# Cross attention on one core: the V projection moved ahead of Q's, the roots ahead of the remainders on GpSimd, and K's parts sent ahead of Q's

## The chip, the cores and the metric

One core of one Trainium2 chip. The time is the device time of one execution in microseconds (us); lower is better. The kernel is written by hand: each engine has its own queue of instructions in program order, and waits on semaphores are written out.

## The reference

```python
def _ada_ln(x, c, W_ss, b_ss):
    h = (x - mean(x)) / sqrt(var(x) + EPS)
    ss = silu(c) @ W_ss + b_ss
    scale, bias = split(ss, 2, axis=-1)
    return (1.0 + scale)[:, None, :] * h + bias[:, None, :]

xq  = _ada_ln(x_q,  t_vec, Wss_q,  bss_q)       # x: 128 x 64 x 128, float32
xkv = _ada_ln(x_kv, t_vec, Wss_kv, bss_kv)      # context: 128 x 64 x 128, float32
q  = (xq @ Wq + bq).reshape(B, 64, 16, 8)       # 16 heads of 8
kv = (xkv @ Wkv + bkv).reshape(B, 64, 2, 16, 8)
k, v = kv[:, :, 0], kv[:, :, 1]
scores = einsum('bqhd,bkhd->bhqk', q, k) / sqrt(8)
attn = softmax(scores)
out = einsum('bhqk,bkhd->bqhd', attn, v).reshape(B, 64, 128)
return x_q + (out @ Wp + bp)
```

## The kernel before, in words

The 128 batches are cut into 16 groups of eight (GB), 512 rows each. A software pipeline runs in steps t = -3 to 17. Step t does four things at once, for four groups: the means, variances and normalised inputs of group t+3 ("norm"), the projections of group t+2 and the preparation of their parts ("prep"), the row maxima of the scores of group t ("maxima", head pairs j = 0 to 7), and the attention itself (scores again, exponential, product with V) of groups t-1 and t-2, three slots behind. A step has eight slots, and each slot has one head pair of each of the last two. Steps 2 to 13 are those in which all of prep and the output side run (`prep and late`); in 2 to 12 norm runs too.

Q and K are each split in three bfloat16 parts: the high part, the middle part of the remainder, and the low part. In the names: `first` (ScalarE, line 477) writes the high part, `rest` (GpSimd, line 389) the remainder `qk_res`, `middle` (ScalarE, line 482) the middle part, `last_part` (GpSimd, lines 398 and 405) the low part. i = 1 is K, i = 0 is Q. K's parts are laid out per head pair half into `kspread`: parts 0 and 1 by VectorE (`spread`, line 668, two copies of 64 partitions each), part 2 by GpSimd (line 405, two subtractions of 64 partitions each). SyncE then sends three, two and one copies of each part into the stacks KS and QS (lines 303 and 311).

What each queue does in a step, in order, as far as the change touches it:

- TensorE: scores of slots 0 and 1 (tile T, line 830), transposes of the normalised x (line 900), transpose of the maxima (line 919), values 0 (tile O, line 844), maxima 0 (tile S, line 861), projection of K (bank C, line 930), maxima 1, projection of Q (bank A, line 940), values 1, scores 2, maxima 2, values 2, scores 3, values 3, scores 4, maxima 3 and 4, values 4, scores 5, projection of V (bank A, line 969), maxima 5, scores 6, values 5, transposes of the output (line 1004), maxima 6, values 6, scores 7, values 7, maxima 7, transposes of the normalised context (line 900), output projection (bank A, line 1031).
- VectorE: scale of x (line 647), means, maximum 0 (line 675), bias of K (line 656), maximum 1, bias of Q, `spread(0)`, maximum 2, `divide(0)`, maximum 3, `spread(1)`, maximum 4, `divide(1)` (lines 683 and 687), maximum 5, scale of the output (line 776), maxima 6 and 7, scale of the context, row statistics.
- ScalarE: exponential 0 (line 469), copy of the transposed maxima (line 524), exponential 1, `first(1)`, exponential 2, `first(0)`, exponential 3, `middle(1)`, exponential 4, `middle(0)`, exponential 5, four copies of V into VB (line 489), exponential 6, normalised context and x (line 457, four instructions each), exponential 7, copy of the output projection (line 560).
- GpSimd: `rest(1)`, `rest(0)`, the reciprocal roots `root_links` (lines 355 to 362), `last_part(1)`, `last_part(0)`, split of the maxima (lines 426 and 428), residual sum Y (line 435), XB (line 443).
- SyncE: the transposed maxima into QS (line 316), output, inputs of group t+4, then the parts K0, Q0, K1, Q1, K2, Q2.

Scores of slot 3 belong to head pair 0 of a new group, and TensorE waits there for the transfer of the maxima (`m_in`).

Of the kernel before, what the change touches and what calls it, by code (L numbers as in the profile page):

```python
# [5 lines left out]
def cross_attention_kernel(  # L6
# [52 lines left out]
    B, L, H = x.shape  # L59
# [15 lines left out]
    AROWS = SROWS + 4  # L75
    LINKS = 4
    RING = 4
    LAG = 3
    HC = DH + 1
    VC = 2 * HC  # L80
# [7 lines left out]
    with ctx:  # L88
# [46 lines left out]

        QS = [sb(f"QS{i}", [P, HP, COLS], bf16) for i in range(RING)]
        KS = [sb(f"KS{i}", [P, HP, GB, 2 * L], bf16) for i in range(RING)]
        VB = [sb(f"VB{i}", [P, GB, HP, VC]) for i in range(RING)]

        nmax = sb("nmax", [P, 2, HP, NP])  # L140
        nmax_b = sb("nmax_b", [P, 2, 2, HP * NP], bf16)
# [118 lines left out]
        def _(sp):  # L260
# [29 lines left out]
            def step(t, ring, load, norm, prep, maxima, early, late):  # L290
                def load_inputs():

                    sp.wait_ge(bstat_ready[0], t + 4)
                    sp.dma_start(C[:, ring], c_g[t + 4]).then_inc(c_in, 16)
                    sp.dma_start(X[:, ring], x_g[t + 4]).then_inc(x_in, 16)

                def k_stack(part):

                    if prep:
                        sp.wait_ge((kspread_ready[0], kspread_ready[1], lo_ready[1])[part], t + 3)  # L300
                        for term in range(TERMS):
                            if K_TERMS[term] == part:
                                sp.dma_start(KS[(ring + 2) % RING][term:SROWS:TERMS, :, :, :],
                                             kspread[:, part, :, :, :]).then_inc(k_in[part], 16)

                def q_stack(part):
                    if prep:
                        sp.wait_ge((hi_ready, mid_ready, lo_ready)[part][0], t + 3)
                        for term in range(TERMS):
                            if Q_TERMS[term] == part:  # L310
                                sp.dma_start(QS[(ring + 2) % RING][term:SROWS:TERMS, :, :],
                                             parts[:, 0, part, :]).then_inc(q_in[part], 16)
                if early:

                    sp.wait_ge(mT_ready, t)
                    sp.dma_start(QS[(ring - 1) % RING][SROWS:AROWS, :, :], nmaxT[:, :]).then_inc(m_in, 16)

                if since(t, 3):
                    sp.wait_ge(y_ready, t - 2)
                    sp.dma_start(o_g[t - 3], Y[:, :, :]).then_inc(y_out, 16)  # L320
                if load:
                    load_inputs()
                k_stack(0)
                q_stack(0)
                k_stack(1)
                q_stack(1)
                k_stack(2)
                q_stack(2)

            steps(sp, step)  # L330
            for k in range(2):
# [6 lines left out]
        def _(pool):  # L338
# [39 lines left out]
            clear_values(2)  # L378
            root_links(1)
            clear_values(3)  # L380

            def step(t, ring, load, norm, prep, maxima, early, late):
                def rest(i):
# [24 lines left out]
                                pool.wait_ge((lo_upper, lo_ready[1])[h2], t + 3)  # L408


                rest(1)
                rest(0)
                if norm and maxima:
                    root_links(t + 3)
                last_part(1)
                last_part(0)
                if t == -2:
                    root_links(2)
                if maxima:

                    pool.wait_ge(max_done[HP - 1], t + 1)
                    if early:
                        pool.wait_ge(mT_done, t)
                    each = nmax[:, :, :, :].rearrange("p h j n -> p h (j n)")
                    ones = unit[:, :].rearrange("p (h c) -> p h c", h=2)
                    nc.gpsimd.tensor_tensor(nmax_b[:, :, 0, :], each, ones, ALU.mult).then_inc(nmax_hi, 1)  # L426
                    pool.wait_ge(nmax_hi, t + 1)
                    nc.gpsimd.tensor_tensor(nmax_b[:, :, 1, :], each, nmax_b[:, :, 0, :],
                                            ALU.subtract).then_inc(nmax_lo, 1)
                if late and t <= GROUPS:  # L430
                    pool.wait_ge(yp_copied, t - 1)
                    pool.wait_ge(xb_ready, t - 1)
                    if since(t, 3):
                        pool.wait_ge(y_out, 16 * (t - 2))
                    nc.gpsimd.tensor_tensor(Y[:, :, :], YP[:, :, :], XB[:, (ring - 2) % RING],  # L435
                                            ALU.add).then_inc(y_ready, 1)
# [13 lines left out]
        def _(act):  # L450
# [20 lines left out]
            def step(t, ring, load, norm, prep, maxima, early, late):  # L471
# [12 lines left out]
                def v_operand(b):  # L484

                    v_src = A_ps[:, :].rearrange("p (n hp h2 d) -> p n hp h2 d", n=NP, hp=HP, h2=2)
                    v_dst = VB[new][:, :, :, :].rearrange("p (n b) hp c -> p n b hp c", b=2)
                    for h2 in range(2):
                        ins = nc.scalar.activation(  # L489
                            v_dst[64 * h2:64 * h2 + 64, :, b, :, h2 * HC:h2 * HC + DH],  # L490
                            v_src[64 * b:64 * b + 64, :, :, h2, :], ACT.Copy)
                    if b:
                        ins.then_inc(v_ready, 1)

                def exp_of_slot(slot):
                    g, j, behind = attended(t, slot)
# [27 lines left out]
                    nc.scalar.activation(nmaxT[:, :], A_ps[:, 0:P // 2].bitcast(bf16),  # L524
                                         ACT.Copy).then_inc(mT_ready, 1)
                exp_of_slot(1)
                if prep:
                    first(1)
                exp_of_slot(2)
                if prep:  # L530
                    first(0)
                if t == -1:
                    normalised_c()
                exp_of_slot(3)
                if prep:
                    middle(1)
                exp_of_slot(4)
                if prep:
                    middle(0)
                if t == -1:  # L540
                    normalised_x()
                exp_of_slot(5)
                if prep:
                    act.wait_ge(v_done, t + 3)
                    if not since(t, -1):
                        act.wait_ge(vb_ready, 2 * RING)
                    if late:
                        act.wait_ge(pv_done[HP - 1], t - 1)
                    v_operand(0)
                    v_operand(1)  # L550
                exp_of_slot(6)
                if norm and maxima:
                    normalised_c()
                    normalised_x()
                exp_of_slot(7)
                if late and t <= GROUPS:
                    act.wait_ge(yp_done, t - 1)
                    if since(t, 3):
# [7 lines left out]
        def _(dve):  # L566
# [74 lines left out]
            def step(t, ring, load, norm, prep, maxima, early, late):  # L641
# [17 lines left out]
                def spread(part, ready, g):  # L659

                    dve.wait_ge(ready[1], g + 1)
                    if since(g, 1):
                        dve.wait_ge(k_in[part], 16 * K_TERMS.count(part) * g)
                    if part == 0 and late:
                        dve.wait_ge(st_done[HP - 1], t - 1)
                    for h2 in range(2):
                        p = slice(64 * h2, 64 * h2 + 64)
                        ins = nc.vector.tensor_copy(kspread[p, part, :, h2, :], by_batch(parts[p, 1, part, :]))  # L668
# [85 lines left out]
                if prep and not maxima:  # L754
                    spread(0, hi_ready, t + 2)
                    biased(A_ps, 0, q_done, q_ready)
                    scaled(t + 3, C_ps, cT[:, (t + 1) % 2, :], 2, cT_done, v_done, 2, cT_ready)
                elif prep:
                    biased(A_ps, 0, q_done, q_ready)
                    spread(0, hi_ready, t + 2)  # L760
                maximum_of_slot(2)
                if late:
# [4 lines left out]
                maximum_of_slot(4)  # L767
                if late:
                    divide(1)
                maximum_of_slot(5)  # L770
                if late:

# [16 lines left out]
        def _(pe):  # L789
# [45 lines left out]
            def values(g, ring, j, prev):  # L835
# [5 lines left out]
                for n in range(NP):  # L841
                    at = (n * 4 + j % 4) * VC
                    for b in range(2):
                        ins = nc.tensor.matmul(O_ps[half][64 * b:64 * b + 64, at:at + VC],  # L844
                                               E[:, j % 2, (2 * n + b) * L:(2 * n + b + 1) * L],
                                               VB[ring][:, 2 * n + b, j, :], start=True, stop=True)
                ins.then_inc(pv_done[j], 1)

            def step(t, ring, load, norm, prep, maxima, early, late):
# [74 lines left out]
                if prep:  # L924
# [3 lines left out]
                    if late:  # L928
                        pe.wait_ge(xT_ready, t + 3)
                    nc.tensor.matmul(C_ps[:, :], wk_r[:, :], cT[:, t % 2, :], start=True, stop=True).then_inc(k_done, 1)  # L930
                maxima_of_slot(1)
                if prep:
                    pe.wait_ge(xT_ready, t + 3)
                    if early:
                        pe.wait_ge(mT_ready, t)
                    elif since(t, -1):
                        pe.wait_ge(v_ready, t + 2)
                    else:
                        pe.wait_ge(fb_ready, 1)
                    nc.tensor.matmul(A_ps[:, :], wq_r[:, :], xT[:, :], start=True, stop=True).then_inc(q_done, 1)  # L940
                if prep and not maxima:
                    occupied(t, 4)
                    pe.wait_ge(cn_ready, t + 4)
# [20 lines left out]
                if prep:  # L964
                    if not maxima:
                        occupied(t, 3)
                    pe.wait_ge(q_ready, t + 3)
                    for n in range(NP):
                        ins = nc.tensor.matmul(A_ps[:, n * H:(n + 1) * H], cT[:, t % 2, n * P:(n + 1) * P],  # L969
                                               wkv[:, H:2 * H], start=True, stop=True)  # L970
                    ins.then_inc(v_done, 1)
                maxima_of_slot(5)
                scores_of_slot(6)
                values_of_slot(5)
# [45 lines left out]
                if late:  # L1020
                    pe.wait_ge(ot_ready, t - 1)
                    if prep:
                        pe.wait_ge(v_ready, t + 3)
                    elif early:
                        pe.wait_ge(mT_ready, t)
                    else:
# [36 lines left out]
```

## Time and profile before

| | us |
|---|---|
| three runs: median (lowest to highest) | 306.08 (305.59 to 310.84) |
| the profiled execution: its own time | 305.26 |
| its span, first to last instruction | 303.5 |
| busy: TensorE | 269.9 (89%) |
| busy: VectorE | 228.9 (75%) |
| busy: ScalarE | 194.2 (64%) |
| busy: GpSimd | 183.9 (61%) |
| DMA queue of the kernel's transfers, share of 16 engines | 71.9% |

The span is a start of some 60 us, then steps of equal length, then a tail in which nothing is prepared any more. The busy share is an average over these, and a TensorE that waits for a weight load or a bank inside a group of matmuls counts as busy.

### The profile page before, as it was taken

Reading aid. Unit: us, or ns where it says so; the run is one execution under the profiler, and the core shown is the slowest. Engines: PE = TensorE matmul, PEld = TensorE weight load, DVE = VectorE, ACT = ScalarE, POOL = GpSimd, SP = SyncE. Lnnn points to the kernel's source line nnn. Section 1 sums busy time; section 2 is a strip of 40 time slices with the busy share of each in tenths; the row PEclk is TensorE's granted clock in tenths of the full one; section 3 lists DMA queues with packets and bytes.
Section 4 is the critical chain, followed back from the end, with each engine's and each line's share of the span. In section 5 each row is a group of like instructions: output and inputs, shape, how many; then the busy total and the mean of one; then the engine's idle time right before and its main releaser. Section 6 shows DMA issues by size and latency. Waiting matters only on the chain.

```text
span 303.5 us, 13840 instructions
## 1 busy us (share of the span) xinstructions
PE 269.9 (89%) x5771; PEld 205.6 (68%) x5771; DVE 228.9 (75%) x609; ACT 194.2 (64%) x417; POOL 183.9 (61%) x232
## 2 busy tenths in 40 slices
PE   5974599989898999999999999899999998999995
PEld 2631344476868686858686877768686867888673
DVE  7875597689788888888888979797978778657113
ACT  2463647295858586867777786958595865553540
POOL 7849659663848585858576776767676764320210
PEclk9999599999999999999999999999999999999999
DMA  6749989994979888888978797969693949410102
GB/s 170 203 50 201 224 234 240 220 213 118 230 192 211 188 218 213 191 211 198 202 216 194 207 201 196 223 185 235 161 250 86 237 112 239 112 31 14 41 4 69
DMA packets 57309, 52.66 MB, mean 174 GB/s; under 512 B 7072, under 2 KB 44832, under 8 KB 57248
## 3 DMA queue, kind: packets, MB, share of 16 engines
q1 hardware_dynamic: 57248, 51.79, 71.9%
q8 instruction: 45, 0.74, 1.1%
q14 instruction: 16, 0.13, 0.2%
HBM read 9.05 MB, written 4.19 MB: 44 GB/s over the span
## 4 chain that ended last, share of the span: by engine, by line
PE 47%; ACT 22%; DVE 15%; issue 7%; DMA 4%; SPq 2%; POOL 1%; DVEq 0%; ACTq 0%; POOLq 0%
ACT XN L457 12%; PE O L844 10%; PE T L830 7%; ACT VB L489 5%; PE bankC L930 5%; PE bankA L940 5%; PE bankA L969 5%; ACT E L469 4%; PE S L861 4%; DVE kspread L668 4%; DVE nmax L675 3%; PE bankC L900 3%; PE O L801 3%; DVE xT L647 3%; DMA KS<-kspread 2%
## 5 line engine op out<-in xcount | busy, mean ns | idle before, releaser
L469 ACT ACTIVATE E<-T 128x512 f32<-128x512 f32 x128 | 75.6, 593 | 39.5 <-PE T L830 31.6
L675 DVE TENSOR_REDUCE nmax<-S 128x8 f32<-128x512 f32 x128 | 87.2, 685 | 18.0 <-PE S L861 16.9
L844 PE MATMUL O<-VB,E 128*64 128x18 f32 x2048 | 80.8, 211 | 5.5 <-DVE ON L687 4.5
L844 PEld LDWEIGHTS O<-VB,E 128*64 128x64 f32 x2048 | 71.7, 138 | 19.3 <-issue 18.1
L389 POOL TENSOR_TENSOR qk_res<-qk,parts 128x512 f32<-128x512 f32 x32 | 37.2, 1163 | 43.9 <-ACT parts L477 43.9
L830 PE MATMUL T<-QS,KS 100*64 100x64 bf16 x2048 | 55.4, 197 | 1.6 <-ACT E L469 0.5
L861 PE MATMUL S<-KS,QS 96*64 96x128 bf16 x1024 | 50.9, 223 | 0.8 <-DVE nmax L675 0.7
L830 PEld LDWEIGHTS T<-QS,KS 100*64 100x64 bf16 x2048 | 44.3, 112 | 8.8 <-issue 3.9
L861 PEld LDWEIGHTS S<-KS,QS 96*64 96x64 bf16 x1024 | 34.3, 109 | 19.0 <-issue 16.2
L477 ACT ACTIVATE parts<-qk 128x512 bf16<-128x512 f32 x32 | 20.0, 626 | 34.2 <-DVE qk L656 34.2
L405 POOL TENSOR_TENSOR kspread<-qk_res,parts 64x512 bf16<-64x512 f32 x32 | 37.0, 1156 | 2.7 <-DMA KS<-kspread 1.0
L668 DVE COPY kspread<-parts 64x512 bf16<-64x512 bf16 x64 | 29.6, 462 | 8.6 <-DMA KS<-kspread 3.2
L435 POOL TENSOR_TENSOR Y<-YP,XB 128x512 f32<-128x512 f32 x15 | 19.1, 1271 | 28.1 <-ACT YP L560 28.1
L457 ACT ACTIVATE XN<-C,shift,rstd 128x128 f32<-128x128 f32 x64 | 26.2, 481 | 8.8 <-POOL shift L362 8.8
L489 ACT ACTIVATE VB<-bankA 64x256 f32<-64x256 f32 x64 | 25.5, 398 | 8.1 <-PE bankA L969 7.6
L900 PE MATMUL bankC<-ident,XN 128*128 128x128 f32 x112 | 18.7, 290 | 12.3 <-ACT XN L457 12.3
L801 PE MATMUL O<-ident_b 128*128 128x512 bf16 x83 | 25.2, 429 | 1.9 <-POOL ident_b L343 1.9
L359 POOL TENSOR_TENSOR rstd<-var_eps,minus_half 128x8 f32<-128x8 f32 x16 | 26.4, 1652 | 0.0
L457 ACT ACTIVATE XN<-X,shift,rstd 128x128 f32<-128x128 f32 x64 | 26.1, 480 | 0.0
L900 PEld LDWEIGHTS bankC<-ident,XN 128*128 128x128 f32 x112 | 12.3, 143 | 16.1 <-ACT XN L457 14.9
L426 POOL TENSOR_TENSOR nmax_b<-nmax,unit 128x64 bf16<-128x64 f32 x16 | 5.1, 320 | 27.5 <-DVE nmax L675 27.5
L482 ACT ACTIVATE parts<-qk_res 128x512 bf16<-128x512 f32 x32 | 20.1, 631 | 1.6 <-POOL qk_res L389 1.6
(91 smaller groups left out, 368.5 us busy)
## 6 DMA issues: line engine op xcount, KB each, us to landing
KS<-kspread SPq DMA_DIRECT2D x96, 256.0 KB, 5.1
QS<-parts SPq DMA_DIRECT2D x96, 128.0 KB, 4.3
C<-in_ctx_dram SPq DMA_DIRECT2D x16, 256.0 KB, 3.7
X<-in_x_dram SPq DMA_DIRECT2D x16, 256.0 KB, 4.2
out_dram<-Y SPq DMA_DIRECT2D x15, 256.0 KB, 3.0
QS<-nmaxT SPq DMA_DIRECT2D x16, 32.0 KB
KS<-head_ones SPq DMA_DIRECT2D x4, 64.0 KB
out_dram<-Y SPq DMA_DIRECT2D x2, 128.0 KB, 1.9
```

Source lines behind the costliest of these rows:

```text
L389: nc.gpsimd.tensor_tensor(qk_res[:, i, :], qk[:, i, :], parts[:, i, 0, :], ALU.subtract).then_inc(res_ready[i], 1)
L405: nc.gpsimd.tensor_tensor(kspread[p, 2, :, h2, :], by_batch(qk_res[p, 1, :]), by_batch(parts[p, 1, 1, :]), ALU.subtract).then_inc((lo_uppe ...
L457: ins = nc.scalar.activation(XN[:, n0 + n, :], inputs[:, ring, n, :], ACT.Identity, bias=shift[:, ring, n0 + n:n0 + n + 1], scale=rstd[:, ...
L469: nc.scalar.activation(E[:, j % 2, :], T_ps[j % 2][:, :], ACT.Exp, scale=SCALE).then_inc(exp_done[j], 1)
L489: ins = nc.scalar.activation(v_dst[64 * h2:64 * h2 + 64, :, b, :, h2 * HC:h2 * HC + DH], v_src[64 * b:64 * b + 64, :, :, h2, :], ACT.Copy)
L668: ins = nc.vector.tensor_copy(kspread[p, part, :, h2, :], by_batch(parts[p, 1, part, :]))
L675: nc.vector.tensor_reduce(nmax[:, :, j, :].rearrange("p h n -> p n h"), S_ps[j % 2][:, :].rearrange("p (n h k) -> p n h k", n=NP, h=2), AX ...
L801: nc.tensor.matmul(bank[:, :], ident_b[:, :], ident_b[:, :].unsqueeze(1).to_broadcast([P, 4, P]), start=True, stop=True)
L830: ins = nc.tensor.matmul(T_ps[j % 2][64 * h2:64 * h2 + 64, b * L:(b + 1) * L], KS[ring][0:AROWS, j, b, h2 * L:(h2 + 1) * L], QS[ring][0:AR ...
L844: ins = nc.tensor.matmul(O_ps[half][64 * b:64 * b + 64, at:at + VC], E[:, j % 2, (2 * n + b) * L:(2 * n + b + 1) * L], VB[ring][:, 2 * n + ...
L861: ins = nc.tensor.matmul(S_ps[j % 2][64 * b:64 * b + 64, n * 2 * L:(n + 1) * 2 * L], QS[ring][0:SROWS, j, c:c + L], KS[ring][0:SROWS, j, 2 ...
L900: ins = nc.tensor.transpose(bank[:, n * P:(n + 1) * P], XN[:, n0 + n, :], ident[:, :])
```

## The change

On steps 2 to 13 the order of work changes; earlier and later steps keep theirs. A fifth V buffer is added (VB 0 to 4, filled with its constants at the start), and the wait ahead of the copies into it names the group that used it three steps ago.

- TensorE: the projection of V stands where Q's stood (behind K's and maxima 1), and waits for the copy of the maxima; Q's stands where V's stood (behind scores 5), and waits for V's copies.
- ScalarE: exponential 1, `first(1)`, V's copies, exponentials 2 and 3, `middle(1)`, exponential 4, normalised context, exponential 5, `first(0)`, exponential 6, normalised x, `middle(0)`, exponential 7.
- VectorE: Q's bias stands behind `divide(1)`; `spread(0)` no longer waits for the scores of the stack's last user, SyncE does.
- GpSimd: roots, `rest(1)`, `last_part(1)`, `rest(0)`, split of the maxima, `last_part(0)`, Y, XB.
- SyncE: all of K's parts, then all of Q's.

```diff
@@ SyncE, step @@
+                if prep and late:
+                    sp.wait_ge(st_done[HP - 1], t - 1)
+                    for part in range(3):
+                        k_stack(part)
+                    for part in range(3):
+                        q_stack(part)
+                else:
+                    for part in range(3):
+                        k_stack(part)
+                        q_stack(part)
@@ GpSimd @@
             clear_values(3)
+            clear_values(4)
...
+                steady = prep and late
+                if steady:
+                    if norm:
+                        root_links(t + 3)
+                    rest(1)
+                    last_part(1)
+                    rest(0)
+                else:
+                    rest(1)
+                    rest(0)
+                    if norm and maxima:
+                        root_links(t + 3)
+                    last_part(1)
+                    last_part(0)
...
+                if steady:
+                    last_part(0)
@@ ScalarE @@
+                def values_copied():
+                    act.wait_ge(v_done, t + 3)
+                    if t + 2 < VRING:
+                        act.wait_ge(vb_ready, 2 * (t + 3))
+                    if since(t, 3):
+                        act.wait_ge(pv_done[HP - 1], t - 2)
+                    v_operand(0)
+                    v_operand(1)
...
+                if prep and late:
                     first(1)
+                    values_copied()
+                    exp_of_slot(2)
+                    exp_of_slot(3)
+                    middle(1)
+                    exp_of_slot(4)
+                    if norm:
+                        normalised_c()
+                    exp_of_slot(5)
                     first(0)
+                    exp_of_slot(6)
+                    if norm:
+                        normalised_x()
                     middle(0)
+                    exp_of_slot(7)
@@ VectorE @@
-                    if part == 0 and late:
-                        dve.wait_ge(st_done[HP - 1], t - 1)
...
-                    biased(A_ps, 0, q_done, q_ready)
+                    if not late:
+                        biased(A_ps, 0, q_done, q_ready)
                     spread(0, hi_ready, t + 2)
...
                     divide(1)
+                if prep and late:
+                    biased(A_ps, 0, q_done, q_ready)
                 maximum_of_slot(5)
@@ TensorE @@
+                def queries():
                     pe.wait_ge(xT_ready, t + 3)
+                    if late:
+                        pe.wait_ge(v_ready, t + 3)
...
+                def value_rows():
+                    if late:
+                        pe.wait_ge(mT_ready, t)
+                    else:
+                        pe.wait_ge(q_ready, t + 3)
...
+                maxima_of_slot(1)
+                if prep and late:
+                    value_rows()
+                elif prep:
+                    queries()
...
+                    if late:
+                        queries()
+                    else:
+                        value_rows()
...
                     if prep:
-                        pe.wait_ge(v_ready, t + 3)
+                        pe.wait_ge(q_ready, t + 3)
```

## Rows read from the trace of the kernel before

**Rows 1.** Stretches: one step (busy us of each engine, count, granted clock, DMA share, GB/s)

```profile
147.20:163.00 15.80, 14.70 (x358) 11.88 (x359) 13.30 (x39) 11.94 (x27) 11.02 (x13) 1.00 0.87 211
```

**Rows 2.** Timeline, TensorE weight loads (start, us, engine, line; idle before and releaser)

```profile
163.47 0.33 PEld L830 LDWEIGHTS T<-QS,KS 100*64 100x64 bf16 x16 [0.21 <-ACT E L469]
...
171.34 0.58 PEld L844 LDWEIGHTS O<-VB,E 128*64 128x64 f32 x16 [0.50 <-issue]
...
177.25 0.42 PEld L900 LDWEIGHTS bankC<-ident,XN 128*128 128x128 f32 x4 [0.63 <-ACT XN L457]
...
179.27 0.33 PEld L830 LDWEIGHTS T<-QS,KS 100*64 100x64 bf16 x16 [0.21 <-ACT E L469]
```

**Rows 3.** Timeline, TensorE matmuls of the same step

```profile
169.64 0.65 PE L844 MATMUL O<-VB,E 128*64 128x18 f32 x16
...
170.36 0.64 PE L861 MATMUL S<-KS,QS 96*64 96x128 bf16 x16
...
172.22 1.16 PE L969 MATMUL bankA<-wkv,cT 128*128 128x128 f32 x8
...
182.72 1.13 PE L940 MATMUL bankA<-xT,wq_r 128*128 128x512 f32 x2
```

**Rows 4.** Timeline, ScalarE in the same step

```profile
170.42 0.63 ACT L482 ACTIVATE parts<-qk_res 128x512 bf16<-128x512 f32 x1
170.94 0.60 ACT L469 ACTIVATE E<-T 128x512 f32<-128x512 f32 x1
...
173.41 1.63 ACT L489 ACTIVATE VB<-bankA 64x256 f32<-64x256 f32 x4 [0.49 <-PE bankA L969]
...
175.07 0.60 ACT L469 ACTIVATE E<-T 128x512 f32<-128x512 f32 x1
...
175.56 1.63 ACT L457 ACTIVATE XN<-C,shift,rstd 128x128 f32<-128x128 f32 x4
...
177.10 1.63 ACT L457 ACTIVATE XN<-X,shift,rstd 128x128 f32<-128x128 f32 x4
...
178.64 0.58 ACT L469 ACTIVATE E<-T 128x512 f32<-128x512 f32 x1
...
183.20 0.63 ACT L477 ACTIVATE parts<-qk 128x512 bf16<-128x512 f32 x1 [1.57 <-DVE qk L656]
```

**Rows 5.** Timeline, VectorE in the same step

```profile
171.74 0.58 DVE L668 COPY kspread<-parts 64x512 bf16<-64x512 bf16 x2
...
172.35 0.69 DVE L675 TENSOR_REDUCE nmax<-S 128x8 f32<-128x512 f32 x1
...
173.79 0.69 DVE L675 TENSOR_REDUCE nmax<-S 128x8 f32<-128x512 f32 x1
...
182.48 0.69 DVE L656 TENSOR_TENSOR qk<-bankC,fb 128x512 f32<-128x512 f32 x1 [0.16 <-PE bankC L930]
```

**Rows 6.** Timeline, GpSimd in the same step

```profile
171.62 1.64 POOL L359 TENSOR_TENSOR rstd<-var_eps,minus_half 128x8 f32<-128x8 f32 x1
```

**Rows 7.** Timeline, GpSimd and VectorE in step 13, which has no roots

```profile
250.46 2.38 POOL L405 TENSOR_TENSOR kspread<-qk_res,parts 64x512 bf16<-64x512 f32 x2
...
250.89 2.09 DVE L668 COPY kspread<-parts 64x512 bf16<-64x512 bf16 x2
...
253.02 0.69 DVE L675 TENSOR_REDUCE nmax<-S 128x8 f32<-128x512 f32 x1
```

**Rows 8.** Timeline: transfer of the maxima, in the same step and in the tail

```profile
180.69 0.56 SPq L316 DMA_DIRECT2D QS<-nmaxT  x1
...
282.74 0.55 SPq L316 DMA_DIRECT2D QS<-nmaxT  x1
...
286.16 0.33 PEld L830 LDWEIGHTS T<-QS,KS 100*64 100x64 bf16 x16 [0.42 <-DMA QS<-nmaxT]
```

**Rows 9.** Groups of instructions: line, engine, op, tile, count (busy us, mean ns)

```profile
L368 POOL MEMSET VB<- 128x1152 f32 x4 | 4.2, 1061 | 0.1
```

**Rows 10.** Timeline, GpSimd at the start, behind its fills

```profile
18.76 1.19 POOL L389 TENSOR_TENSOR qk_res<-qk,parts 128x512 f32<-128x512 f32 x1 [2.34 <-ACT parts L477]
```

More of the change, by code:

```diff
@@ L77, in cross_attention_kernel @@
     RING = 4
+    VRING = 5
     LAG = 3
@@ L137, in cross_attention_kernel @@
         KS = [sb(f"KS{i}", [P, HP, GB, 2 * L], bf16) for i in range(RING)]
-        VB = [sb(f"VB{i}", [P, GB, HP, VC]) for i in range(RING)]
+        VB = [sb(f"VB{i}", [P, GB, HP, VC]) for i in range(VRING)]
         nmax = sb("nmax", [P, 2, HP, NP])
@@ L322, in step @@
                     load_inputs()
[L323 to L328, printed above, removed]
+                if prep and late:
[8 more added lines that the diff above has]
+                        q_stack(part)
             steps(sp, step)
@@ L408, in last_part @@
                                 pool.wait_ge((lo_upper, lo_ready[1])[h2], t + 3)
[L411 to L416, printed above, removed]
+                steady = prep and late
[12 more added lines that the diff above has]
+                    last_part(0)
                 if t == -2:
@@ L486, in v_operand @@
                     v_src = A_ps[:, :].rearrange("p (n hp h2 d) -> p n hp h2 d", n=NP, hp=HP, h2=2)
-                    v_dst = VB[new][:, :, :, :].rearrange("p (n b) hp c -> p n b hp c", b=2)
+                    v_dst = VB[(t + 2) % VRING][:, :, :, :].rearrange("p (n b) hp c -> p n b hp c", b=2)
                     for h2 in range(2):
@@ L526, in step @@
                 exp_of_slot(1)
-                if prep:
+                if prep and late:
                     first(1)
-                exp_of_slot(2)
-                if prep:
-                    first(0)
[L532 to L538, printed above, removed]
-                    middle(0)
-                if t == -1:
-                    normalised_x()
@@ L542, in step @@
[L542 to L554, printed above, removed]
@@ L555, in step @@
-                exp_of_slot(7)
+                    values_copied()
[6 more added lines that the diff above has]
+                    exp_of_slot(5)
+                    first(0)
+                    exp_of_slot(6)
+                    if norm:
+                        normalised_x()
+                    middle(0)
+                    exp_of_slot(7)
+                else:
+                    if prep:
+                        first(1)
+                    exp_of_slot(2)
+                    if prep:
+                        first(0)
+                    if t == -1:
+                        normalised_c()
+                    exp_of_slot(3)
+                    if prep:
+                        middle(1)
+                    exp_of_slot(4)
+                    if prep:
+                        middle(0)
+                    if t == -1:
+                        normalised_x()
+                    exp_of_slot(5)
+                    if prep:
+                        values_copied()
+                    exp_of_slot(6)
+                    if norm and maxima:
+                        normalised_c()
+                        normalised_x()
+                    exp_of_slot(7)
@@ L845, in values @@
                                                E[:, j % 2, (2 * n + b) * L:(2 * n + b + 1) * L],
-                                               VB[ring][:, 2 * n + b, j, :], start=True, stop=True)
+                                               VB[g % VRING][:, 2 * n + b, j, :], start=True, stop=True)
                 ins.then_inc(pv_done[j], 1)
@@ L930, in step @@
                     nc.tensor.matmul(C_ps[:, :], wk_r[:, :], cT[:, t % 2, :], start=True, stop=True).then_inc(k_done, 1)
-                maxima_of_slot(1)
-                if prep:
+                def queries():
                     pe.wait_ge(xT_ready, t + 3)
-                    if early:
+                    if late:
+                        pe.wait_ge(v_ready, t + 3)
+                    elif early:
                         pe.wait_ge(mT_ready, t)
@@ L940, in step @@
                     nc.tensor.matmul(A_ps[:, :], wq_r[:, :], xT[:, :], start=True, stop=True).then_inc(q_done, 1)
+                def value_rows():
[3 more added lines that the diff above has]
+                        pe.wait_ge(q_ready, t + 3)
+                    for n in range(NP):
+                        ins = nc.tensor.matmul(A_ps[:, n * H:(n + 1) * H], cT[:, t % 2, n * P:(n + 1) * P],
+                                               wkv[:, H:2 * H], start=True, stop=True)
+                    ins.then_inc(v_done, 1)
+                maxima_of_slot(1)
[3 more added lines that the diff above has]
+                    queries()
                 if prep and not maxima:
@@ L966, in step @@
                         occupied(t, 3)
[L967 to L971, printed above, removed]
+                    if late:
+                        queries()
+                    else:
+                        value_rows()
                 maxima_of_slot(5)
```

## The prediction

> **What bounds the kernel now.** First the stretches, cut by step: one step takes 15.80 us, TensorE is busy for 14.70 of them, and the next engine, VectorE, for 13.30; the granted clock is 1.00 throughout [rows 1]. Every step from 2 to 12 looks alike (score slot 1 starts at 163.47 and again at 179.27, 15.80 apart [rows 2]), so the change is worth twelve times what it does to one of these, and one period is what has to be worked out. Next the timeline of TensorE's weight loads, where the gaps are: score slot 1 waits 0.21 for exponential seven, values 4 waits 0.50 (VectorE's first division is late), and the transposes of the context wait 0.63 for the normalised rows [rows 2]. The reader is to see there that TensorE does not run free: 0.21 + 0.50 + 0.63 = 1.34 us of 15.80 are waits, and each is a matter of order on ScalarE or VectorE. That is what a reordering can win. What it can lose isn't seen in a list of waits: it is a new chain, and for that the queues have to be walked.
>
> **The walk through one changed step.** I count from the start of score slot 1's weight load on TensorE to the same point a step later, and take every distance as the start-to-start distance of the same pair of operations in the trace, so that semaphore delays are in it.
>
> TensorE up to its second projection does what it did. Slot 1 at 179.27, second projection at 182.72: 3.45 [rows 2, 3]. That projection is now V's, and waits for nothing late (the copied maxima are long there). V's matmuls to V's first copy on ScalarE: 172.22 to 173.41, 1.19; at 4.64. The four copies up to the exponential behind them: 173.41 to 175.07, 1.66; so exponential 2 starts at 6.30 [rows 3, 4]. `first(1)` stands ahead of the copies and is out of their way: K's bias comes 3.21 after slot 1 (182.48), `first(1)` at 3.93 (183.20) and ends 0.63 later, at 4.56 [rows 4, 5]. Values 3 on TensorE wait for exponential 2; this is a new stall of some 0.7, which takes the place of the 0.50 at values 4. Exponential 3 follows 0.49 later and `middle(1)` 0.49 after that (the distance of an exponential to what follows, 175.07 to 175.56 [rows 4]), at 7.28. It runs 0.63 [rows 4], and K's middle part is ready at 7.9.
>
> Two engines wait for it: GpSimd with `last_part(1)` and VectorE with `spread(1)`. GpSimd has done Y, XB, roots and `rest(1)`, end to end, by some 7.3, an estimate, and starts at 8.0, with 0.1 for the semaphore. VectorE first has maximum 3, whose scores TensorE gives only after values 3: exponential 2 ends at 6.9, values 3 to maxima 3 is 169.64 to 170.36, 0.72 [rows 3], and with some 0.5 for the matmuls maximum 3 starts at 8.2 and `spread(1)` 0.61 later, at 8.8 (the distance 171.74 to 172.35 stands for it [rows 5]). So the copies of `spread(1)` start 0.8 behind GpSimd's two subtractions.
>
> **What that costs is the heart of the matter.** In a step of before the two copies take 0.58 together [rows 5], because GpSimd is then in the power of the roots, 1.64 long but eight elements wide (171.62 [rows 6]). In step 13 the roots are missing, GpSimd starts its subtractions at 250.46, and the same two copies started at 250.89 take 2.09; VectorE is free for maximum 4 at 253.02, that is 2.56 after GpSimd's start, just behind its end (250.46 + 2.38) [rows 7]. The roots between `rest` and `last_part` were a cover, and the change takes it off in all steps. So maximum 4 starts at 8.0 + 2.56 = 10.56, where without the clash it would start at 8.8 + 0.6 = 9.4: 1.16 lost.
>
> The Trainium skill, "SBUF — State Buffer", section "Who interferes with whom", has the mechanism: VectorE's copies in a two-port mode and GpSimd share a pair of ports as an exclusive lock, and whoever issues second fully blocks. The trace agrees (2.09 against 0.58). The rule speaks against this change, and it says too that the maxima, the divisions and the bias, each with at most one input in SBUF, are not hit.
>
> From there: maximum 4, the second division, then Q's bias in the place of maximum 5, 172.35 to 173.79, 1.44: 12.00 [rows 5]. Bias to `first(0)`, 182.48 to 183.20, 0.72: 12.72 [rows 4, 5]. `first(0)` to exponential 6, as 170.42 to 170.94, 0.52: 13.24. Exponential 6 to normalised x, 0.49: 13.73. Normalised x to what follows, 177.10 to 178.64, 1.54: 15.27, which is now `middle(0)`, 0.52 more to exponential 7: 15.79 [rows 4]. Exponential 7 to score slot 1, 178.64 to 179.27, 0.63: **16.42** [rows 2, 4]. TensorE has its own way from exponential 6 (values 7, maxima 7, transposes, output projection) and comes out within 0.15 of this.
>
> So the period goes from 15.80 to 16.42, +0.62. Times 12 steps (2 to 13; the last has less to normalise but the same chain up to exponential 6): +7.4. The profiled execution's 305.26 would become 312.7; the median is 0.82 above that execution, so 313.5, or +2.4%. A measurement of this kernel can tell about 2% from no change.
>
> **The parts that cost nothing, and their cover.** The three waits of before go: the context is normalised three slots earlier, the first division comes sooner as Q's bias is out of its way, exponential 7 has 1.5 us less ahead of it. They are all inside the new chain and don't add to the gain. The fifth V buffer costs GpSimd one fill of 1.06 and two small ones at the start, and lies in a gap of 2.34 [rows 9, 10]; if the cover were gone, 0 to 1.5 us once. The wait for the stack's last user moves from VectorE to SyncE, where only K's and Q's parts stand behind it; the scores it waits for end about when K's high part is laid out: 0. Copies of V wait for a use two groups back: 0. K's six transfers of a step need to land a step and a half later; sending Q's behind them costs nobody time in them. DMA is busy 0.87 of the step [rows 1] and moves the same bytes, so at 16.4 it has more room. The bound on V's and Q's matmuls in the other place (weights loaded behind other groups) is -0.1 to +0.1 a step, as no row has them there; I take 0, from 1.16 and 1.13 long groups that wait for nothing [rows 3].
>
> **Rivals.**
>
> *The clash does not happen or costs nothing (faster).* If `spread(1)` runs in 0.6, for instance because its copies get in between GpSimd's two subtractions, maximum 4 starts at 9.4, all behind it moves up 1.16 and the period is 15.26: 12 times -0.54 = -6.5, 299.6. It decides at the point where `spread(1)` starts ahead of `last_part(1)`. Against it: maximum 3 stands in VectorE's queue and is itself held by exponential 2, and in step 13 the second copy did not get in between [rows 7]. For it: 0.8 is not much in a chain of ten links. Chance 0.12.
>
> *Partly absorbed.* VectorE or TensorE have slack that the sum doesn't see, the period stays within 15.4 to 16.0: 301 to 308. Chance 0.16.
>
> *The maxima's transfer comes late (slower still).* Q's low part and Q's middle parts are now sent right ahead of the maxima's transfer. Before, that is issued 1.42 after slot 1 (180.69 less 179.27), and in the quiet tail it takes 3.42 until TensorE goes on (282.74 to 286.16) [rows 2, 8]. Changed, SyncE is busy with Q's low part until about 1.7, so it lands at 5.1 when nothing stands in its way, and score slot 3 must start by 6.3 so as not to hold exponential 3. With a queue of 1.5 us ahead of it, the period is 0.3 to 0.4 longer: up to 12 x 0.4 = 4.8, 318. Chance 0.10.
>
> **How the numbers follow.** The forecast 313.5 has 0.62; around it each of some ten links can be off by 0.03 to 0.05, and the clash by a quarter of a microsecond: 309 to 317 by itself. The range has to leave out no more than 2 in 10: 302 to 318 takes in the latter rival and most of the absorbed case, and leaves out the fast one. Slower by over 2% means above 312.2, and the forecast is only 1.3 above that line: of its 0.62 I give 0.41 to that side, plus 0.10 from the late transfer, 0.51. Within 2% (300.0 to 312.2): 0.21 and 0.16 and a little of the fast rival, 0.39. Faster: 0.10.
>
> **What would show it.** In the timeline of a changed step: the two copies at `spread(1)` at 1.6 to 2.1 instead of 0.58, ending right behind GpSimd's `last_part(1)`; TensorE waiting ahead of the output transposes (some 0.8) and of values 3 (some 0.7), and none at values 4 or the context's transposes; a step of 16.4. It is wrong if the copies last 0.6, if step and chain differ by more than 0.2 although they don't, or if score slot 3 waits for a DMA.

## The result and the profile after

The changed kernel takes 313.1 us (median of 4 runs, 312.89 to 314.87) against 306.59 for the kernel before beside it: ratio 1.0226, 95% interval 1.018 to 1.0273. The forecast was 313.5. Its profiled execution has 313.25, with a span of 311.5 (before: 303.5). Ratios and times here and below leave out executions that ran disturbed, at a lower granted clock and some per cent longer; the profiled executions of experiments 4, 7 and 8 are among those.

The stretch of one step of the changed kernel (columns as in [rows 1]):

```profile
170.15:186.50 16.35, 14.69 (x353) 11.92 (x354) 14.03 (x40) 11.99 (x27) 10.95 (x14) 1.00 0.76 196
```

The step is 16.35 long and not 15.80; TensorE, ScalarE and GpSimd are busy for as long as before [rows 1], VectorE alone for 0.73 more, at the same work. What TensorE stands idle in a step goes from 1.10 (15.80 less 14.70) to 1.66 (16.35 less 14.69), and that is the whole difference. Where VectorE's extra time sits is seen in the timeline of GpSimd and VectorE in that step, changed kernel:

```profile
173.84 1.16 POOL L395 TENSOR_TENSOR qk_res<-qk,parts 128x512 f32<-128x512 f32 x1
...
176.06 2.38 POOL L411 TENSOR_TENSOR kspread<-qk_res,parts 64x512 bf16<-64x512 f32 x2 [1.06 <-ACT parts L498]
176.23 0.69 DVE L710 TENSOR_REDUCE nmax<-S 128x8 f32<-128x512 f32 x1 [0.99 <-PE S L899]
...
176.84 1.76 DVE L703 COPY kspread<-parts 64x512 bf16<-64x512 bf16 x2
...
178.63 0.69 DVE L710 TENSOR_REDUCE nmax<-S 128x8 f32<-128x512 f32 x1
...
179.96 0.68 DVE L693 TENSOR_TENSOR qk<-bankA,fb 128x512 f32<-128x512 f32 x1
```

The two copies of K's middle part start 0.78 behind GpSimd's two subtractions and end with them: 1.76 against 0.58 in [rows 5], the picture of step 13 in [rows 7]. And TensorE's weight loads of the same step, where the waits are:

```profile
175.03 0.55 PEld L882 LDWEIGHTS O<-VB,E 128*64 128x64 f32 x16 [0.67 <-ACT E L485]
...
176.16 0.57 PEld L882 LDWEIGHTS O<-VB,E 128*64 128x64 f32 x16
...
180.11 0.42 PEld L1058 LDWEIGHTS bankC<-ident,ON 128*128 128x128 f32 x4 [0.99 <-issue]
...
182.67 0.42 PEld L938 LDWEIGHTS bankC<-ident,XN 128*128 128x128 f32 x4
```

The waits of [rows 2] at values 4 and at the context's transposes are gone. In their place stand 0.67 at values 3 (exponential 2, behind V's copies) and 0.99 at the output's transposes, which the profile puts down to "issue" but which end with VectorE's division, itself behind the blocked copies. The two together are 1.66, the three of before 1.34. These are waits of weight loads; the matmuls behind them wait less, 0.37 and 0.47 before, 0.55 and 0.92 after.

### The profile page after: what moved, and what is told of

Its sections match the earlier page's. It is cut to its first block, busy times and chain, and to the rows that moved or that the text cites. A ratio compares the mean times of both kernels' runs of the same rounds, so it can differ in the third digit from the quotient of the medians.

```text
span 311.5 us, 13858 instructions
## 1 busy us (share of the span) xinstructions
PE 268.5 (86%) x5771; PEld 204.8 (66%) x5771; DVE 237.7 (76%) x609; ACT 195.1 (63%) x417; POOL 184.7 (59%) x235
## 4 chain that ended last, share of the span: by engine, by line
PE 55%; DVE 13%; issue 9%; ACT 9%; DMA 1%; POOL 1%; SPq 0%; DVEq 0%; POOLq 0%; ACTq 0%
PE O L882 14%; PE S L899 9%; PE T L868 7%; DVE bstat L613 6%; ACT VB L505 5%; PE bankA L987 5%; PE bankC L968 4%; PE bankA L979 4%; PE bankC L1058 3%; PE O L839 3%; ACT E L485 3%; DVE xT L684 3%; DVE cT L684 2%; PE S L839 2%; PE bankA L1085 1%
## 5 line engine op out<-in xcount | busy, mean ns | idle before, releaser
L485 ACT ACTIVATE E<-T 128x512 f32<-128x512 f32 x128 | 74.0, 590 | 24.6 <-PE T L868 16.3
L868 PE MATMUL T<-QS,KS 100*64 100x64 bf16 x2048 | 53.0, 197 | 1.1 <-ACT E L485 0.9
L703 DVE COPY kspread<-parts 64x512 bf16<-64x512 bf16 x64 | 42.7, 667 | 8.2 <-DMA KS<-kspread 4.1
L868 PEld LDWEIGHTS T<-QS,KS 100*64 100x64 bf16 x2048 | 43.1, 112 | 7.2 <-issue 3.5
L839 PE MATMUL O<-ident_b 128*128 128x512 bf16 x83 | 24.5, 417 | 1.9 <-POOL ident_b L348 1.9
L987 PE MATMUL bankA<-wkv,cT 128*128 128x128 f32 x128 | 19.4, 297 | 2.0 <-DVE qk L693 2.0
```

Of the source, the lines that this page charges most:

```text
L485: nc.scalar.activation(E[:, j % 2, :], T_ps[j % 2][:, :], ACT.Exp, scale=SCALE).then_inc(exp_done[j], 1)
L839: nc.tensor.matmul(bank[:, :], ident_b[:, :], ident_b[:, :].unsqueeze(1).to_broadcast([P, 4, P]), start=True, stop=True)
L868: ins = nc.tensor.matmul(T_ps[j % 2][64 * h2:64 * h2 + 64, b * L:(b + 1) * L], KS[ring][0:AROWS, j, b, h2 * L:(h2 + 1) * L], QS[ring][0:AR ...
```

## The experiments

Periods are the distance of two projections of K in the trace, the one that most steps of a kernel have (before 15.80, changed 16.35). Single steps are longer in all of them (before one of 16.15, changed one of 16.67).

**1. GpSimd waits for the copies.** In the changed kernel:

```diff
                     rest(1)
+                    pool.wait_ge(kspread_ready[1], t + 3)
                     last_part(1)
```

> The changed kernel with one wait added: on steps 2 to 13 GpSimd waits for VectorE's two copies of K's middle part (spread 1) before it starts its own two subtractions (K's low part). Nothing else differs. My theory (the clash of these two costs 1.15 us a step, all of it on the path): the two copies last 0.58 again instead of 1.76, TensorE's wait ahead of the output transposes (0.99) goes, the period falls from 16.35 to about 15.25, and the time to about 300 us, faster than the kernel before. Rival A (V's copies ahead of exponential two, with the 0.67 wait at values three, made the step longer): the period stays at 16.2 or more. Rival B (GpSimd's later subtractions then delay K's low part, Q's remainder and the exponentials): the period falls by less than 0.5.

300.4 us, ratio to the kernel before 0.9805 (0.9738 to 0.9872); period 15.17. Timeline of this kernel, VectorE and GpSimd:

```profile
169.86 0.58 DVE L704 COPY kspread<-parts 64x512 bf16<-64x512 bf16 x2
...
170.52 2.39 POOL L411 TENSOR_TENSOR kspread<-qk_res,parts 64x512 bf16<-64x512 f32 x2 [2.51 <-DVE kspread L704]
...
172.17 0.42 PEld L1059 LDWEIGHTS bankC<-ident,ON 128*128 128x128 f32 x4
```

One added wait gives 1.18 a step, though GpSimd now stands idle for 2.51 and its subtractions start later. The copies last 0.58 and TensorE's wait of 0.99 has gone. The clash is a cause, of the size forecast (1.16). Rival A is out as the only cause, but its wait of 0.67 at values 3 is still there in this kernel.

**2. Only V's copies cut in two and two**, no wait for GpSimd:

```diff
-                    values_copied()
+                    values_copied()      # v_operand(0) alone
                     exp_of_slot(2)
+                    v_operand(1)
                     exp_of_slot(3)
```

> The changed kernel with V's four copies on ScalarE cut in two and two, around exponential two; no added wait, so the clash stays. My theory: TensorE's wait at values three (0.67) goes, but K's middle part is ready when it was and GpSimd's subtractions start when they did, the copies still end with them, and the period stays within 0.15 of 16.35: no gain. Rival A (the wait at values three is what lengthened the step): the period falls by about 0.65, the time by about 8 us.

This missed: 302.4 us, ratio 0.9842 (0.98 to 0.9884), period 15.38. The period falls by 0.97, more than rival A gave it (0.65) and nearly as much as in experiment 1. Timeline of this kernel (it ends behind the first of GpSimd's two subtractions):

```profile
184.77 1.45 DVE L705 COPY kspread<-parts 64x512 bf16<-64x512 bf16 x2
...
184.81 1.25 POOL L411 TENSOR_TENSOR kspread<-qk_res,parts 64x512 bf16<-64x512 f32 x1 [1.22 <-ACT parts L498]
```

With values 3 no longer late, maximum 3 comes earlier, and the copies start 0.04 ahead of GpSimd, not 0.78 behind. The first passes, the second waits for GpSimd's first subtraction, and the pair ends 1.41 behind GpSimd's start where it was 2.54 (178.60 less 176.06). On TensorE the wait of 0.67 at values 3 is gone, one of 0.21 at values 4 has come, and the wait at the output's transposes is 0.49 instead of 0.99: together 0.96 less.

```profile
168.91 0.58 PEld L884 LDWEIGHTS O<-VB,E 128*64 128x64 f32 x16 [0.21 <-issue]
...
172.35 0.42 PEld L1060 LDWEIGHTS bankC<-ident,ON 128*128 128x128 f32 x4 [0.49 <-issue]
```

So V's block of four copies was also a reason why VectorE's copies lay so badly. I had let the start of the pair stand and only asked when it would end.

**3. Both, and what the wait at values 3 is worth by itself.** The edits of 1 and 2 together:

> The changed kernel with both: GpSimd waits for VectorE's two copies, and V's copies are cut in two and two around exponential two. It asks what the wait at values three is worth once the clash is gone. My theory: nothing or nearly, because exponential five, behind the long normalised context on ScalarE, then holds values five at the same time as before; the period stays within 0.15 of 15.17 and the time within 2 us of 300.4. Rival (the stall at values three is a cost of its own, and the first run took away only the other half): the period falls by 0.5 or more, to 14.6.

294.9 us, ratio 0.9592 (0.9506 to 0.9677), period 14.70. Here the rival holds: 0.47 a step beside the clash. My reason for "nothing" was a misread queue: values 5 wait for exponential 4, not for exponential 5, so the normalised context on ScalarE held nobody. The trace has the 0.47 as the 0.67 that is gone at values 3, less a wait of 0.21 at values 4. Against 16.35, the wait alone gives 1.18, the cut alone 0.97, both 1.65: they share half a microsecond. At this period TensorE, with the same work, is busy for 14.44 of 14.70, where the kernel before had 14.70 of 15.80:

```profile
161.52:176.22 14.70, 14.44 (x353) 11.80 (x354) 13.02 (x40) 12.05 (x27) 10.94 (x14) 1.00 0.88 220
```

Only 0.26 of a step is left to win by order alone, and experiments 4 and 9 won nothing.

**4. Both, and the normalised context cut in halves too** (two instructions ahead of exponential 5, two behind):

> The kernel of the added wait, and in it ScalarE's two long blocks cut in halves: V's copies two ahead of exponential two and two behind it, the normalised context two ahead of exponential five and two behind it. My theory: once the clash is gone, the next term is ScalarE's order, the waits of TensorE at values three (0.67) and at values five; the period falls to 14.6, the time to about 292 us. Rival (the DMA queues or VectorE's end of the step, scale of the context, eight row statistics, scale of x, bind by then): the period stays near 15.2 and the time near 300.

294.7 us, ratio 0.9599 (0.9563 to 0.9636), period 14.70. The time came within 3 us of the forecast, but by experiment 3 the context's cut gave nothing of it. (The period is read from steps at a granted clock of 1.00.)

**5. The roots first, alone, in the kernel before.**

```diff
+                if norm and maxima and prep and late:
+                    root_links(t + 3)
                 rest(1)
                 rest(0)
-                if norm and maxima:
+                if norm and maxima and not (prep and late):
                     root_links(t + 3)
                 last_part(1)
```

> The kernel before with one part of the change: the reciprocal roots stand first in GpSimd's queue on steps 2 to 12. My theory: the roots no longer cover VectorE's two copies of K's middle part, these last 1.6 to 2.1 us instead of 0.58, the output transposes start 1.0 later, of which the vanished wait for the normalised context (0.63) gives some back; the period goes from 15.80 to about 16.2, the time up by 4 to 6 us. Rival (the order on GpSimd is harmless and the clash in the changed kernel comes from the new order on ScalarE): within 1 us of the kernel before.

313.1 us, ratio 1.0207 (1.0178 to 1.0235), period 16.44, a little more than forecast: this one move costs as much as the whole change. Timeline of this kernel:

```profile
172.67 1.16 POOL L389 TENSOR_TENSOR qk_res<-qk,parts 128x512 f32<-128x512 f32 x1
...
172.87 1.41 DVE L670 COPY kspread<-parts 64x512 bf16<-64x512 bf16 x2 [0.25 <-PE T L832]
...
175.06 0.26 PEld L863 LDWEIGHTS S<-KS,QS 96*64 96x64 bf16 x8 [0.60 <-DVE nmax L677]
175.26 2.38 POOL L405 TENSOR_TENSOR kspread<-qk_res,parts 64x512 bf16<-64x512 f32 x2
...
176.24 1.55 DVE L670 COPY kspread<-parts 64x512 bf16<-64x512 bf16 x2
```

Both pairs of copies clash here, the high part's with K's remainder and the middle part's with the subtractions; maxima 4 wait 0.60 for maximum 2, which stands behind the first pair, and that I had not counted.

**6. GpSimd's two subtractions cut in four**, in the changed kernel:

```diff
-                                nc.gpsimd.tensor_tensor(kspread[p, 2, :, h2, :], ...)
+                                for q in range(cuts):
+                                    bs = slice(q * GB // cuts, (q + 1) * GB // cuts)
+                                    ins = nc.gpsimd.tensor_tensor(kspread[p, 2, bs, h2, :], ...)
```

> The changed kernel, with GpSimd's two subtractions of K's low part on steps 2 to 13 cut in four of half the batches each; same work, same place in the queue, no added wait. It asks whether a copy of VectorE waits for the one GpSimd instruction that is running or for all that GpSimd does. My theory: it waits for the one running, so the shorter ones release it sooner; the two copies last 0.9 to 1.4 together instead of 1.76, end before GpSimd does, and the period falls from 16.35 by 0.3 to 0.8, the time by 4 to 9 us. Rival (both engines share the bandwidth of the memory all along, or GpSimd keeps the port between its instructions): the copies last 1.7 or more and the time stays within 1 us of 313.1.

309.0 us, ratio 1.0074 (1.0032 to 1.0115), period 16.01. Timeline of this kernel:

```profile
172.74 2.73 POOL L414 TENSOR_TENSOR kspread<-qk_res,parts 64x256 bf16<-64x256 f32 x4 [1.08 <-ACT parts L502]
...
173.52 1.42 DVE L707 COPY kspread<-parts 64x512 bf16<-64x512 bf16 x2
```

The copies last 1.42 and end at 174.94, half a microsecond before GpSimd does (175.47). A copy waits for the GpSimd instruction that is running, not for GpSimd's whole work, and shorter instructions release it sooner. The gain, 0.34 a step, is at the low end of what I gave.

**7. The normalised context back behind exponential 6**, in the kernel of experiment 3:

> The kernel with GpSimd's wait and V's copies cut around exponential two (295.2 us, period 14.70), with one part of the change undone: the normalised context goes back behind exponential six, next to the normalised x. My theory: exponential seven comes 1.5 later, score slot 1 waits for it about 1.3, and the context's transposes wait about 0.5; the period goes to 15.8 to 16.1 and the time to 308 to 311 us. So this part of the change is what pays for it. Rival (ScalarE has the slack, the part is worth nothing): within 2 us of 295.2.

307.8 us, ratio 1.0021 (0.9966 to 1.0077), period 16.00, as forecast (the time a little under the 308 to 311). TensorE's weight loads of this kernel, from a step at a granted clock of 1.00:

```profile
194.72 0.42 PEld L940 LDWEIGHTS bankC<-ident,XN 128*128 128x128 f32 x4 [0.61 <-ACT XN L474]
...
197.25 0.33 PEld L870 LDWEIGHTS T<-QS,KS 100*64 100x64 bf16 x16 [0.73 <-ACT E L486]
```

The wait of 0.63 at the context's transposes [rows 2] is back as 0.61, and score slot 1 waits 0.73, where I had said 1.3. This part of the change is worth 1.30 a step once the clash and V's block are out of its way: without it nothing is left of what experiment 3 had won on the kernel before.

**8. SyncE's order alone put back to K0, Q0, K1, Q1, K2, Q2**, in the changed kernel:

> The changed kernel with SyncE's queue alone put back to K0, Q0, K1, Q1, K2, Q2 (its new wait for the scores stays). My theory: K's parts ahead of Q's neither cost nor gave anything, as the transfers are needed a step and a half later: within 1 us of 313.1, the period within 0.1 of 16.35. Rival (the order of the transfers matters, by K0 and K1 landing late or the maxima's transfer behind K2): slower by 3 us or more; if K's parts first was itself a cost, faster by as much.

A miss of my theory: 342.9 us, ratio 1.1165 (1.1059 to 1.1271). The rival had the direction and one of its two causes, the maxima's transfer behind K2, but not the size. What SyncE waited for in this kernel, and TensorE's and SyncE's timeline:

```profile
SPq L312 <- ACT parts L492: 74.1, 12, 6.8
...
PE T L867 <- DMA QS<-nmaxT: 15.9, 11, 3.1
```

```profile
194.48 0.22 PE L956 MATMUL bankA<-ident_b,nmax_b 128*128 128x128 bf16 x1
...
196.78 0.69 SPq L317 DMA_DIRECT2D QS<-nmaxT  x1
...
201.26 0.44 PE L867 MATMUL T<-QS,KS 100*64 100x64 bf16 x16 [1.50 <-DMA QS<-nmaxT]
```

With Q projected at slot five, Q0 is ready only when `first(0)` has run, and SyncE stands at it for 6.2 a step while K1 and K2, ready, queue behind it. All of K1 to Q2 then goes out at the end of the step and the maxima's transfer behind them: 2.30 after its transpose, where the changed kernel has 0.73 (168.93 to 169.66). TensorE waits for it 11 times, two of them in the tail. In the trace these waits are the smaller part of what it costs. The profiled execution took 358.1 us at a mean granted clock of 0.851, against 0.984 for the changed kernel; even the two runs behind the 342.9 had 0.90. From K's projection of step 2 to that of step 13 it needs 198.6 us, the changed kernel 180.0. The six periods of these eleven at a clock of 1.00 together are 3 us longer than six changed ones; the five at 0.70 to 0.90 have the rest. Behind step 13's projection come 86 us at a clock of 0.64, where the changed kernel has 59.5 at 1.00:

```profile
270.00:356.00 86.00, 77.82 (x1375) 62.92 (x1372) 32.04 (x59) 26.68 (x49) 15.57 (x18) 0.64 0.22 58
```

In the step from 87.85 on, TensorE stands idle for 1.37 (for the maxima's transfer, until 93.28) and for 1.31 (until 99.04), and from 100 to 106 the granted clock is 0.50, the lower of its two levels. That the idle stretches bring the clock down is an inference from this order; no run here tests it.

**9. Q's low part sent behind the maxima's transfer**, in the kernel of experiment 4:

> The kernel with the added wait and both of ScalarE's blocks cut, and in it Q's low part is sent by SyncE behind the maxima's transfer of the next step and not ahead of it. My theory: on full steps the maxima land in time anyway, only in the two shorter steps of the tail does TensorE wait for them, so 0.5 to 1 us less than the 294.3 of that kernel. Rival (the maxima's late transfer held full steps too): 3 us or more less.

294.9 us, ratio 0.9598 (0.954 to 0.9656), against 0.9599: no difference that can be measured. The rival's 3 us lie outside both intervals taken together; 0.5 us is less than such runs can tell apart.

**10. The scale of x ahead of x's row statistics**, in the kernel of experiment 9:

> The same kernel, with VectorE's scale of x put ahead of x's four row statistics. TensorE's projection of K waits for that scale. My theory: it comes 0.1 to 0.3 earlier a step, the mean and variance no later than before, and the time falls by 1 to 3 us to some 291 to 292. Rival (the transposes' own latency holds it, 0.86 behind them): no change.

296.7 us, ratio 0.9666 (0.9605 to 0.9726), period 14.95: a miss, slower by 0.25 a step. VectorE and TensorE in this kernel:

```profile
162.65 0.66 DVE L721 TENSOR_REDUCE nmax<-S 128x8 f32<-128x512 f32 x1
163.23 0.68 DVE L704 TENSOR_TENSOR qk<-bankC,fb 128x512 f32<-128x512 f32 x1
...
165.93 0.55 PEld L895 LDWEIGHTS O<-VB,E 128*64 128x64 f32 x16 [0.30 <-ACT E L490]
```

The scale itself comes 0.19 sooner behind the transposes (0.69 instead of 0.88), as forecast. But x's statistics, 0.86 long, now stand between scale and maximum 0, so the mean and variance are later, which I had excluded. K's bias starts right behind that maximum, 1.80 after K's projection and not 1.13 as in the kernel of experiment 9, where it waited 0.15 for TensorE; so `first(1)`, V's copies and exponential 2 are late, and values 3 wait 0.30.

## Why the prediction was right, point by point

*The chain.* Counted from score slot 1's load (168.08 in the changed kernel, by the distance 2.07 from there to K's projection, as before), forecast and trace go together: exponential 2 at 6.30 and 6.30; `middle(1)` at 7.28 and 7.27; GpSimd's start 8.0 and 7.98; the copies' 8.8 and 8.76; maximum 4 at 10.56 and 10.55; Q's bias at 12.00 and 11.88. The rest runs 0.1 ahead of the forecast. In the end not exponential 7 but TensorE's own way from values 7, said to lie within 0.15 of it, and VectorE's run from maximum 7 to the scale of x close the loop, at 16.35 instead of 16.42.

*The clash.* Forecast 1.16 from step 13; experiment 1 gives back 1.18, experiment 5 makes it in the kernel before with one move, experiment 6 shows that it goes by the running instruction. That is shown. The Trainium skill's rule of the exclusive lock ("SBUF — State Buffer", "Who interferes with whom") agrees with all three. One thing here doesn't agree with it: by the Trainium skill the lock is held for the whole instruction, but the two copies take 0.58 beside the power of the roots (in the changed kernel 0.59, the high part's copies), so this GpSimd instruction of eight elements a partition did not hold them up during its 1.64. Why, no run here shows.

*The sum.* It was 12 x 0.62 = 7.4; the span grew by 8.0. Of that, 6.04 are eleven periods (K's projections of steps 2 and 13 are 173.95 apart before, 179.99 after), 0.55 each. Behind step 13's projection come 0.68: some from step 13, 0.3 from the tail's first step, where TensorE waits 0.73 for the maxima (next fence) and waited 0.42 before; so the rival of the late transfer is real, but in one step. The last 1.28 lies ahead of step 2 (70.75 and 72.03), where the other kernels here have 70.6 to 72.1, also the one of experiment 5 without a fifth buffer (71.19): scatter of the start, which I hadn't in the range of the sum. That the median came within 0.4 us is in part luck: 0.07 a step too much, 0.8 in all, and 1.3 of the start, which has nothing to do with the change, cancel.

```profile
271.01 0.58 PEld L868 LDWEIGHTS T<-QS,KS 100*64 100x64 bf16 x32 [0.73 <-DMA QS<-nmaxT]
```

*What was right without a reason given.* K's parts first I put down as costing nobody time, which holds; that Q's later slot makes it necessary (experiment 8) I didn't see. And I named one term as the whole loss. The loss is two things that meet: the roots' cover taken away, and V's four copies in one block, which hold maximum 3 until GpSimd has begun (experiments 1 to 3). The other terms of the change pay: without the clash it is 2% faster than before, with V's block cut too 4%.

## What to carry to other kernels

When the order on one engine changes, list what GpSimd runs in the same microsecond as each of VectorE's copies between two SBUF tiles: here such a pair took 0.58 alone and 1.76 beside GpSimd's subtractions. A slow instruction of GpSimd that touches little data can be the cover that makes a schedule work. A wait that holds GpSimd back until the copies are done can be worth more than the time in which it stands idle (experiment 1).

Cut long blocks of ScalarE where an exponential that another engine waits for stands behind them. When a producer moves to a later slot, move its transfers in the DMA-issuing queue too, or all that is ready queues behind it (experiment 8).

## What the runs showed that I had not expected

Two costs that meet on one resource don't add: 1.18 and 0.97 a step by themselves, 1.65 together. And the smallest edit had the largest effect of all: the order of six groups of transfers, of the same bytes, 342.9 against 313.1 us, in a kernel whose DMA engines are busy for 0.76 of a step. In its trace most of the extra time lies where the granted clock is low, and why it fell there is open.
